# Issuing the first two low-rank weight chunks from ScalarE's queue instead of SyncE's

## The diff under test

The two loads of chunks 0 and 1 leave SyncE's program and become the first two instructions of ScalarE's, ahead of its table load. Destination, source and semaphores are the same; the remaining SyncE loads keep their order.

```diff
             def load_base(stage):
                 sp.dma_start(bases[stage][:, :, :], base[stage, :, :, :]).then_inc(s_base[stage], 16)
 
-            load_w2(0, 0)
-            load_w2(0, 1)
             load_base(0)
             load_w2(0, 2)
             load_w2(0, 3)
@@
         @block.scalar
         def _(act):
             a = nc.scalar
+            for c in range(2):
+                act.dma_start(w2s[0][:, c, :], w2[0, c, :, :]).then_inc(s_w2[0][c], 16)
             a.preload_act_table(ACT.Sqrt)
             act.wait_ge(s_const, 1)
             act.wait_ge(s_var, 1)
```

## The computation

```python
c = layernorm(ada_emb) * ln_gamma + ln_beta
h = gelu(c @ W1 + bias1)                      # (B, 256)
w = h @ W2 + bias2                            # W2: (256, 8192)
a1, b1, a2, b2 = split(w).reshape(B, D, 8)
u = einsum('btd,bdr->btr', x, a2)
mid = gelu(x @ base_down + einsum('btr,blr->btl', u, b2))
v = einsum('blr,btl->btr', b1, mid)
x = x + x + mid @ base_up.T + einsum('bkr,btr->btk', a1, v)
...
for e in range(E):
    out += w_be[:, e] * mask[e] * (gelu(x @ ew1[e] + eb1[e]) @ ew2[e] + eb2[e])
x = x + out + gelu(x @ sw1 + sb1) @ sw2 + sb2
```

## The kernel as it stood

| | |
|---|---|
| time, median of 3 runs | 320.06 us (317.96 to 321.61) |
| the profiled execution: its own time | 321.6 us |
| its span in the trace | 319.8 us |
| TensorE matmul busy | 312.0 us (98%) |
| VectorE / ScalarE busy | 173.3 us (54%) / 112.7 us (35%) |
| chain that ended last | PE 95%, DMA 2% |
| mean granted TensorE clock | 0.983 |

### One profiled run, no edit

One profiled execution on the slowest core, in us unless ns is written; L12 is line 12 of the kernel. 1 busy time (PEld: TensorE's weight loads), 2 busy tenths in 40 slices (PEclk: granted clock), 3 DMA queues, 4 the chain that ended last, 5 costly groups with the idle time before them and its releaser, 6 DMA issues.

```text
span 319.8 us, 3865 instructions
## 1 busy us (share of the span) xinstructions
PE 312.0 (98%) x1540; PEld 255.8 (80%) x1540; DVE 173.3 (54%) x267; ACT 112.7 (35%) x180; POOL 1.4 (0%) x22
## 2 busy tenths in 40 slices
PE   7899999999999999999999999999999999999995
PEld 6477788888888888888888888888888888888884
DVE  2039699867755735366526366444574353534442
ACT  4324577632234322435231444223342222131310
POOL 1000000000000000000000000000000000000000
PEclk9589999999999999999999999999999999999999
DMA  7999600000703210012300122110010000000101
GB/s 230 409 404 417 260 3 1 0 2 0 262 4 130 66 66 2 0 66 72 128 0 0 36 98 91 40 48 21 0 66 1 0 0 2 0 0 2 66 1 66
DMA packets 6370, 24.46 MB, mean 76 GB/s; under 512 B 712, under 2 KB 712, under 8 KB 5328
## 3 DMA queue, kind: packets, MB, share of 16 engines
q1 hardware_dynamic: 6352, 24.22, 20.6%
HBM read 22.12 MB, written 2.10 MB: 76 GB/s over the span
## 4 chain that ended last, share of the span: by engine, by line
PE 95%; DMA 2%; SPq 0%; ACT 0%; issue 0%; DVEq 0%; DVE 0%; ACTq 0%
PE down_ps L675 15%; PE down_ps L674 15%; PE down_ps L673 15%; PE up_ps L675 14%; PE up_ps L674 14%; PE up_ps L673 14%; PE down_ps L690 3%; DMA w<-w 2%; PE up_ps L766 1%; PE down_ps L717 1%; PE up_ps L772 1%; PE up_ps L767 1%; PE up_ps L680 1%; PE down_ps L684 0%; PE down_ps L854 0%
## 5 line engine op out<-in xcount | busy, mean ns | idle before, releaser
L479 DVE CAST h_hi<-act_out 128x1024 fp32r<-128x1024 f32 x48 | 33.3, 694 | 113.8 <-ACT act_out L331 113.8
L331 ACT ACTIVATE act_out<-up_ps,bias_sel 128x512 f32<-128x512 f32 x64 | 44.1, 689 | 118.6 <-PE up_ps L675 118.6
L481 DVE TENSOR_TENSOR h_lo<-act_out,h_hi 128x1024 fp32r<-128x1024 f32 x48 | 58.8, 1226 | 1.6
L673 PE MATMUL up_ps<-x_hi,wa_lo 128*128 128x512 f32 x128 | 49.9, 390 | 0.0
L675 PE MATMUL up_ps<-x_lo,wa_hi 128*128 128x512 f32 x128 | 49.8, 389 | 0.0
L675 PE MATMUL down_ps<-h_lo,wa_hi 128*128 128x512 f32 x128 | 49.8, 389 | 0.0
L673 PE MATMUL down_ps<-h_hi,wa_lo 128*128 128x512 f32 x128 | 49.8, 389 | 0.0
L674 PE MATMUL down_ps<-h_hi,wa_hi 128*128 128x512 f32 x128 | 49.8, 389 | 0.0
L674 PE MATMUL up_ps<-x_hi,wa_hi 128*128 128x512 f32 x128 | 49.8, 389 | 0.0
L331 ACT ACTIVATE act_out<-up_ps,par 128x512 f32<-128x512 f32 x32 | 21.9, 688 | 47.4 <-PE up_ps L675 47.4
L674 PEld LDWEIGHTS down_ps<-h_hi,wa_hi 128*128 128x128 f32 x128 | 24.0, 188 | 5.0
(11 more groups left out here) (125 smaller groups left out, 317.6 us busy)
## 6 DMA issues: line engine op xcount, KB each, us to landing
landing<-experts SPq DMA_DIRECT2D x20, 512.0 KB, 4.0
w<-w SPq DMA_DIRECT2D x8, 1024.0 KB, 15.2
x<-xT SPq DMA_DIRECT2D x4, 512.0 KB, 15.6
yT<-x SPq DMA_DIRECT2D x8, 256.0 KB, 2.1
par<-small SPq DMA_DIRECT2D x1, 313.0 KB, 2.9
w1s<-w SPq DMA_DIRECT2D x1, 256.0 KB, 3.4
base_w<-base SPq DMA_DIRECT2D x1, 256.0 KB, 10.2
w1s<-base SPq DMA_DIRECT2D x1, 256.0 KB, 20.2
```

Source lines behind the costliest of these rows:

```text
L331: a.activation(act_out[:, pair % 2, j, :], up_ps[:, 2 * (pair % 2) + j, :], func, **bias(j)).then_inc(s_gelu, 1)
L479: v.tensor_copy(hi, src).then_inc(s_hi, 1)
L481: v.tensor_tensor(lo, src, hi.bitcast(fp32), ALU.subtract).then_inc(s_split, 1)
L673: mm(dst, w_lo, v_hi, start=start, stop=False)
```

## Expected

TensorE was taken as the chain to the end after the first 10 us; the first low-rank product starting at 9.0 instead of 10.1 us gave 320.06 - 1.1 = 319.0 us, range 315.6 to 322.4.

## Measured

The kernel now needs 1.7% more time.

| | before | after |
|---|---|---|
| median time | 319.91 us (317.96 to 321.74, 6 runs) | 324.91 us (324.39 to 325.83, 6 runs) |
| ratio to before, 95% interval | | 1.0173 (1.0132 to 1.0214) |
| profiled execution: time, span | 321.6 us, 319.8 us | 324.5 us, 322.7 us |
| its mean granted TensorE clock | 0.983 | 0.984 |

The kernel became slower by about 5 us.

A forecast was written before the change was run, and what follows sets the result against it.

The forecast's parts named there:

- what bounds the stretch: First 10 us: first low-rank product waits 1.50 us for chunk 0; its start is passed on almost one to one.
- equal bytes for both queues: Shared DMA engines: one 1.05 MB chunk takes 2.7 us; with equal bytes per queue, `par` and `w1s` are delayed 1.4 us.
- a saving of 1.1 us: First low-rank product: starts when `h_diag` comes, near 9.0 us instead of 10.1 us, so 1.1 us saved.
- The case in which both chunks pass first: Both chunks ahead of `par` and `w1s`: 5.3 us instead of 1.4, `h_diag` near 12.9, about 323 us; slower by over 1%: 0.11.
- one delay for two loads: Start of kernel: `par` and `w1s` both 1.4 us late; variance chain and `w1s` product slide with it, `h_diag` near 9.0 us.
- a slack of 2.5 us: Before the first low-rank product: `h_diag`, ready at 7.62 us, may come 2.5 us later before anything is lost.
- The low stretch: Granted clock, halved from 8-10 us, back at 18-20 us: expected to stay, moved a little; if it vanished, 4 us or more gained.

## Review

### Why the prediction was wrong

**The main cause.** Moved to ScalarE's queue, the two 1 MB chunks pass ahead of the two small loads that start the whole chain: `par`, which the normalisation reads, and `w1s`, the weights that the first real TensorE product (here the `w1s` product) needs. The DMA engines take packets from the two queues in turns: in the first 9 us of the changed kernel 275 packets of ScalarE's queue (2.08 MB) passed beside 308 of SyncE's (0.64 MB). A chunk is 128 rows of 8 KB, `par` 128 rows of 2.4 KB and `w1s` 128 of 2 KB, so that one whole chunk passes while `par` is read and the second while `w1s` is. `par` landed 5.6 us after its issue instead of 2.9, `w1s` 8.5 us instead of 3.4, and the `w1s` product, at the head of the chain, started at 9.76 instead of 5.95 us. With `w1s` put ahead of the chunks in ScalarE's queue, `par` landed 4.0 and `w1s` 4.2 us after issue and the kernel took 320.6 us, ratio to the kernel before 1.0015 (0.998 to 1.005): the whole loss hangs on the landing of these two loads. With only the first chunk on ScalarE `par` was as late (5.5 us) but `w1s` no longer waited for, and executions of equal mean clock were 1.5 us longer than before instead of 2.8: about half of the plain delay is `par`'s, the rest `w1s`'s. The Trainium skill, page "DMA: Bandwidth & Descriptors", section "Queues, rings and completion order", says that each DMA engine goes round the queue rows that have work and switches at packet boundaries. The packet counts agree on the turns, and no run here shows how many rows one turn holds.

**Right: what bounds the stretch.** The first low-rank product waited 1.5 us for chunk 0, the prediction took this as what could be saved, and that wait did vanish. Its reading that what happens there is passed on to the end held too: the first product with `x` started 2.92 us later (27.27 instead of 24.35 us), the span grew by 2.9 us, and TensorE made up 95% of the chain in both traces.

**Wrong: equal bytes for both queues.** The prediction priced the sharing at 1.4 us for both small loads together, by letting equal bytes pass from each queue. Measured were 2.7 us on `par` and 5.1 us on `w1s`, the time of one and of two whole chunks. This is the step that turned a saving of 1.1 us into a loss; the `w1s` product came 3.8 us late, not 1.4. With the chunks cut into packets of 2 KB, the same bytes in the same queues, `w1s` landed at 7.3 us instead of 9.7 (in part perhaps because the pieces of the second chunk were issued behind it), and the second chunk, now the one with the short packets, landed so late that TensorE waited 7.2 us for it: by then 1171 packets of SyncE's queue (5.12 MB) and 1152 of ScalarE's (2.10 MB) had passed, and the kernel took 329.4 us. That is turns by packet and not by byte. The delay was not simply in proportion to packet size: of 5.1 us for `w1s` 2.7 were left with packets a quarter as long. The case in which both chunks pass first had been written down as the strongest way to a slower kernel, at 5.3 us for `w1s` and about 323 us, with 11% for slower by over 1%. Its price for `w1s` was nearly the measured 5.1 us; its chance was too small. That its whole, 2.8 us over the kernel before, is also what executions of equal clock show is partly luck: it had the first low-rank product start with `h_diag` at 12.9 us, while `h_diag` was there at 11.6 us and the product started at 13.96 us, behind TensorE's own work at half clock.

**Wrong: one delay for two loads, and a slack of 2.5 us.** `h_diag` (the gelu of the `w1s` product's result, the other input of the first low-rank product) was said to have 2.5 us to spare, and that product to start as soon as `h_diag` comes, at 9.0 us. Once the `w1s` product is the late one, everything behind it on TensorE slides too, dummies included, so only the 1.5 us of waiting for chunk 0 could absorb anything. Even by the prediction's own 1.4 us of delay the dummies would have ended at 8.64 + 1.4 = 10.0 us, and 0.1 us would have been saved instead of 1.1. In the two traces:

- `w1s` product later: 9.76 - 5.95 = +3.8 us
- no wait for chunk 0: -1.5 us
- the clock now falls earlier in the chain of work, so that the rank-bias products (two small ones behind the `w1s` product) take 2.07 us instead of 1.13, the dummies behind them 1.22 instead of 0.71, and the `w1s` product 1.12 instead of 0.99: +1.6 us
- the clock comes back earlier in the chain of work, at 20 to 22 us: the later dummies take 2.62 us instead of 2.93 and the first `rank_side_b` 1.12 instead of 1.71: -0.9 us

Together +3.0 us; the spans differ by 2.9 us.

**Half right: the clock.** The low stretch stayed and moved, as said. But its moving was priced at nothing, and the medians are 5 us apart where the two profiled executions are 2.9. At equal mean clock (0.983 and 0.984) the executions of the two kernels lie at 319.7 and 320.0 against 322.5 to 322.8 us, again 2.8 us. The typical execution of the kernel before, though, is one at 0.988, 318.3 us, half of 42, while the changed kernel had none above 0.984 in ten but one: five there and four at 0.977 or 0.978, near 323.8 us. So about 2 of the 5 us go with a clock that is low for longer. What brings that is open: 17 instead of 10 dummy products ahead of the `w1s` product, with the idle time there cut from 3.1 to 1.2 us, left the fall of the clock where it was and gave 324.6 us, not to be told from the changed kernel (one of its four executions, at a clock of 0.988, took 321.2 us of span, 2.9 us above the kernel before at that clock); and the executions near a mean clock of 1.00 fit no line (316 and 320 us in the kernel before).

**Not the cause: ScalarE's own program.** Its table load starts 0.9 us later, at 1.67 us, and is over at 2.95 us, long before the variance it waits for at 7.4 us. With ScalarE issuing one transfer more than in the changed kernel the loss was gone. And with only the first chunk on ScalarE the kernel took 321.8 us, ratio 1.006 (1.002 to 1.010): `w1s` landed 6.3 us after its issue, and some 3 of the 5 us of the medians were back, 1.2 of the 2.8 us at equal clock. That run alone would also fit a loss that halves with ScalarE's issuing; the one with three transfers on ScalarE doesn't.

### What to carry to other kernels

In these traces a second DMA queue was no second road: what it held took turns with the first one by packet, so rows of 8 KB in one queue held up rows of 2 KB in the other for about their own length each time, though the small loads were issued at the same moment. Before moving a large load to another queue, look at which small loads are in flight then and whether they head the chain; here it was enough to put the small load ahead of the large ones in the same queue (320.6 us instead of 324.9). Price such a move by counting packets in both queues, not bytes, and check what the whole chain behind the small load does, not only the tile that it feeds.

### What the runs showed of the hardware

- Turns by packet between the two queues hold roughly over a long stretch: 1171 to 1152 packets in 21.4 us, at 5.12 to 2.10 MB. Over a short one they can be less even: 219 to 143 in 6.3 us with one chunk moved.
- Packets of 2 KB among the small loads moved 205 GB/s from 2 to 4 us, those of 8 KB 304 GB/s, at the same busy share of the DMA engines (0.84 and 0.82).
- One unchanged kernel on one core has executions of 315.8 to 320.3 us of span, which mostly, but not always, go with the mean granted clock (0.983 to 1.00). A single profiled execution of each of two kernels can so misstate their distance by 2 us.
